# Splitting the probabilities and values of the second grouped attention loop into fp32r parts

**Trace summary.** One profiled execution on the slowest core, in us unless ns is written; L12 is line 12 of the kernel. 1 busy time (PEld: TensorE's weight loads), 2 busy tenths in 40 slices (PEclk: granted clock), 3 DMA queues, 4 the chain that ended last, 5 costly groups with the idle time before them and its releaser, 6 DMA issues.

```text
span 1533.4 us, 25763 instructions
## 1 busy us (share of the span) xinstructions
PE 1428.3 (93%) x7720; PEld 1215.8 (79%) x7720; DVE 935.9 (61%) x1846; ACT 597.1 (39%) x1301; POOL 788.9 (51%) x869
## 2 busy tenths in 40 slices
PE   7898789899999999999978999999999999999958
PEld 6555687688888888888767889888898989898845
DVE  7777785566665656657553574646556564656544
ACT  4774562433343433334223343434333343424311
POOL 2912353756556655655354563736464655646330
PEclk9999899999999999999999999999999999999978
DMA  4100351677777867777732664655647474746640
GB/s 157 49 1 15 137 179 56 216 255 233 247 227 251 262 215 239 241 247 250 240 111 82 204 220 152 201 168 171 199 146 230 135 234 141 235 132 211 194 129 28
DMA packets 200462, 269.85 MB, mean 176 GB/s; under 512 B 12594, under 2 KB 144050, under 8 KB 199890
## 3 DMA queue, kind: packets, MB, share of 16 engines
q1 hardware_dynamic: 200402, 269.12, 54.8%
HBM read 167.36 MB, written 101.71 MB: 175 GB/s over the span
## 4 chain that ended last, share of the span: by engine, by line
PE 79%; DVE 9%; issue 5%; ACT 3%; DMA 3%; POOL 1%; ACTq 0%; SPq 0%; POOLq 0%; DVEq 0%
PE bank L863 20%; PE bank L747 17%; PE bank L748 16%; PE bank L749 16%; PE bank L1882 3%; PE bank L1909 2%; PE bank L837 1%; DVE negm L1046 1%; DMA moved<-PR 1%; DMA PD<-moved 1%; ACT P L1562 1%; PE bank L1815 1%; PE bank L1788 1%; PE bank L1732 1%; POOL PR L1177 1%
## 5 line engine op out<-in xcount | busy, mean ns | idle before, releaser
L1177 POOL TENSOR_SCALAR PR<-PR,lrec 128x768 f32<-128x768 f32 x256 | 234.1, 915 | 448.4 <-DVE lrec L1059 448.4
L863 PE MATMUL bank<-PT,V 128*128 128x256 f32 x1536 | 364.2, 388 | 24.2 <-issue 23.4
L863 PEld LDWEIGHTS bank<-PT,V 128*128 128x128 f32 x1536 | 290.8, 195 | 64.1 <-issue 26.8
L1067 DVE STREAM_TRANSPOSE PT<-PD 128x768 f32<-128x768 f32 x256 | 248.4, 971 | 50.2 <-DMA PD<-moved 48.3
L953 ACT ACTIVATE PR<-bank,nmx,qsc 128x768 f32<-128x768 f32 x128 | 127.1, 993 | 291.2 <-DVE nmx L1051 287.2
L957 ACT ACTIVATE PR<-bank,negm 128x768 f32<-128x768 f32 x128 | 115.5, 902 | 253.5 <-DVE negm L1054 248.2
L747 PE MATMUL bank<-KTh,qTh 128*128 128x512 f32 (+1 forms) x512 | 187.5, 366 | 13.9 <-ACT PR L953 5.6
L748 PE MATMUL bank<-KTl,qTh 128*128 128x512 f32 (+1 forms) x512 | 173.1, 338 | 0.0
L749 PE MATMUL bank<-KTh,qTl 128*128 128x512 f32 (+1 forms) x512 | 172.7, 337 | 0.0
L1054 DVE TENSOR_REDUCE negm<-bank 128x1 f32<-128x768 f32 x128 | 121.3, 948 | 29.4 <-PE bank L749 27.1
L1046 DVE TENSOR_REDUCE negm<-bank 128x1 f32<-128x768 f32 x128 | 121.0, 946 | 15.7 <-PE bank L749 14.5
(11 more groups left out here) (255 smaller groups left out, 2989.0 us busy)
## 6 DMA issues: line engine op xcount, KB each, us to landing
moved<-PR SPq DMA_DIRECT2D x256, 384.0 KB, 2.9
PD<-moved SPq DMA_DIRECT2D x256, 384.0 KB, 3.6
WQraw<-in_wq SPq DMA_DIRECT2D x64, 256.0 KB, 3.9
WOraw<-in_wo SPq DMA_DIRECT2D x64, 256.0 KB, 4.1
WKVraw<-in_wkv SPq DMA_DIRECT2D x16, 512.0 KB, 4.6
GUraw<-in_gu SPq DMA_DIRECT2D x8, 896.0 KB, 5.2
WDraw<-in_wd SPq DMA_DIRECT2D x7, 512.0 KB, 3.3
C2raw<-in_ctx SPq DMA_DIRECT2D x1, 2048.0 KB, 10.7
```

The source lines that it names most:

```text
L863: ins = pe.matmul(m[:, 0:2 * P], V[:, base + k, :], PT[:, i % 2, k, :], start=(k == 0), stop=(k == KT6 - 1))
L1067: v.transpose(dst.rearrange("p k (c j) -> p c k j", c=4), PD[:, t % 4, :].rearrange("p (c k i) -> p c k i", c=4, i=32))\
L1177: pool.tensor_scalar(PR[:, t % 4, :], PR[:, t % 4, :], lrec[:, t % 4:t % 4 + 1], 1.0, ALU.mult, ALU.mult).then_inc(s.pn, 1)
```

**Old kernel.**

| what | value |
|---|---|
| time, median of 3 | 1533.01 us |
| profiled execution | 1535.21 us, span 1533.4 us, granted clock 0.975 |
| PE busy | 1428.3 us (93%) |
| DVE busy | 935.9 us (61%) |
| ACT busy | 597.1 us (39%) |
| POOL busy | 788.9 us (51%) |
| `bank<-PT,V` matmuls, both loops | x1536 records, 364.2 us busy |
| DVE `PT<-PD` transposes | x256, mean 971 ns |
| DVE `negm<-bank` maxima of the second loop | x128, mean 946 ns |
| ACT `PR<-bank` exponentials of the second loop | x128, mean 993 ns |

**Task.**

```python
x = x + L0_attn(norm(x)); x = x + L0_xattn(norm(x)); x = x + L0_ffn(norm(x))
x = x + L1_attn(norm(x))           # first grouped loop of the kernel (A4)
x = x + L1_xattn(norm(x), context) # second grouped loop (A5)
x = x + L1_ffn(norm(x))

def L1_xattn(latents, context):
    kv = concatenate([context, latents], axis=1)
    q = rms_norm(latents @ Wq, q_norm_w)      # per head of 128
    k = rms_norm(kv @ Wk, k_norm_w)
    v = kv @ Wv
    probs = softmax(q @ k.T / sqrt(128))      # float32
    return (probs @ v) @ Wo
```

**Modification.** In the second loop alone the turned probabilities PT are split into PTh (a copy on ScalarE) and PTl (a subtraction on VectorE), the values into Vh (ScalarE) and Vl (GpSimd), and each fp32 product becomes three fp32r products. The product of a pair comes one step later, and some steps of the plan are moved. The output weights are loaded into the place of their low parts, later in the pass, in both loops, and split in steps 12 to 15. A few semaphores are merged to make room for the new ones.

```diff
     for p in range(NQT // 2):
-        s = 2 * p + LAG + 2
+        s = 2 * p + pv_lag
...
-        WOraw = r("WOraw", [P, 2, D])
+        WOraw = [at(f"WOraw{i}", [P, D], F32, r.end + i * size([P, D], F32)) for i in range(REP)]
...
         A4 = attention(0, False, OwnSems(sem, "a4", False), a["wq1"], a["wkv1"], a["wo1"],
-                       2, 6, 2, (14, 2, 4, 10), (9, 11), XTh, XTl, cols4, wk4)
+                       2, 6, 2, (14, 2, 4, 10), (9, 11), LAG + 2, (5, 6, 6, 8), 6, XTh, XTl, cols4, wk4)
         A5 = attention(NKV, True, OwnSems(sem, "a5", True), a["wq2"], a["wkv2"], a["wo2"],
-                       12, 12, 4, (12, 1, 4, 8), (7, 9, 10, 10, 11, 12), XCh, XCl, cols5, wk5)
+                       12, 12, 4, (12, 1, 3, 7), (9, 9, 10, 10, 11, 12), LAG + 3,
+                       (6, 7, 8, 9), 7, XCh, XCl, cols5, wk5)
...
-                    pe.wait_ge(s.m_turned, NQT * G + 2 * i + 2)
+                    if A.split:
+                        pe.wait_ge(o.v_lo, G - A.g0 + 1)
+                        pe.wait_ge(o.p_lo, 8 * (G - A.g0) + i + 1)
+                    else:
+                        pe.wait_ge(s.m_turned, NQT * G + 2 * i + 2)
...
+                    if A.split:
+                        ins = three(pe, m[:, 0:2 * P],
+                                    [(Vh[:, base + k, :], Vl[:, base + k, :], PTh[:, i % 2, k, :],
+                                      PTl[:, i % 2, k, :]) for k in range(KT6)])
...
+            def high(g, p):
+                act.wait_ge(s.m_turned, NQT * g + 2 * p + 2)
+                wait(act, s.pv_done, 8 * g + p - 1)
+                act.activation(PTh[:, p % 2, :, :], PT[:, p % 2, :, :], ACT.Copy).then_inc(o.p_hi, 1)
...
                     if own:
                         exps(g, t)
+                    if A.split and t % 2 == 0:
+                        pair(kind, high, g, t // 2 - (LAG + 1) // 2)
...
+            def low_part(g, p):
+                v.wait_ge(o.p_hi, 8 * (g - A.g0) + p + 1)
+                v.tensor_tensor(PTl[:, p % 2, :, :], PT[:, p % 2, :, :],
+                                PTh[:, p % 2, :, :].bitcast(F32), ALU.subtract).then_inc(o.p_lo, 1)
...
                     if own:
                         maxes(g, t)
+                    if A.split and t % 2 == 1 and kind != "pro":
+                        pair(kind, low_part, g, (t - 1) // 2 - (LAG + 1) // 2)
...
+            def values_low(g):
+                wait_alone(s.v_copied, g + 1)
+                wait_alone(s.pv_done, 8 * g)
+                pool.tensor_tensor(Vl[:, :, :], KVraw[:, :, HD:2 * HD], Vh[:, :, :].bitcast(F32),
+                                   ALU.subtract).then_inc(o.v_lo, 1)
...
-                    if t in (9, 10, 11, 13):
-                        split_wo(g, (9, 10, 11, 13).index(t))
+                    if t >= 12:
+                        split_wo(g, t - 12)
+                    if A.split and t == 8:
+                        values_low(g)
...
-                            if (9, 11, 12, 12, 13, 14)[j] == t:
+                            if (11, 11, 12, 12, 13, 14)[j] == t:
                                 rms_keys(g + 1, j)
...
-                load_wo(sp, A, g, 0)
-                load_wo(sp, A, g, 1)
...
-                    if t == 9:
+                    if t == 10:
+                        load_wo(sp, A, g, 0)
+                        load_wo(sp, A, g, 1)
+                    if t == 12:
                         load_wo(sp, A, g, 2)
-                    if t == 10:
+                    if t == 13:
                         load_wo(sp, A, g, 3)
```

More of the change, by code:

```diff
@@ L132, in __init__ @@
         self.mraw = sem(f"{name}_mraw")
+        self.v_lo = sem(f"{name}_v_lo")
+        self.p_hi = sem(f"{name}_p_hi")
+        self.p_lo = sem(f"{name}_p_lo")
 class Attention:
@@ L139, with attention_plan @@
 LAG = 5
-VSTEP = 6
-WO_STEPS = (5, 6, 6, 8)
-def attention_plan(n_kv, n_ktr, q_steps, kv_steps, normed):
+def attention_plan(n_kv, n_ktr, q_steps, kv_steps, pv_lag, wo_steps, normed):
     early = {s: [] for s in range(NQT)}
@@ L165, in attention_plan @@
     for t in range(NT):
-        late[WO_STEPS[t]].append(("wo", t, -1))
+        late[wo_steps[t]].append(("wo", t, -1))
     for j, s in enumerate(kv_steps):
@@ L368, in build @@
         KVraw = r("KVraw", [P, 12, 2 * HD])
+        Vh = at("Vh", [P, 12, HD], F32R, r.end)
         V = r("V", [P, 12, HD])
-        WOraw = r("WOraw", [P, 2, D])
+        Vl = r("Vl", [P, 12, HD], F32R)
         WOh = [r(f"WOh{i}", [P, D], F32R) for i in range(REP)]
+        WOraw = [at(f"WOraw{i}", [P, D], F32, r.end + i * size([P, D], F32)) for i in range(REP)]
         WOl = [r(f"WOl{i}", [P, D], F32R) for i in range(REP)]
@@ L377, in build @@
         PD = r("PD", [P, 4, KEYS])
+        PTl = at("PTl", [P, 2, KT6, 2 * P], F32R, r.end)
         PT = r("PT", [P, 2, KT6, 2 * P])
+        PTh = r("PTh", [P, 2, KT6, 2 * P], F32R)
         assert r.end <= top, r.end
@@ L426, in build @@
         ln_st = sem("ln_st")
-        ln_var = sem("ln_var")
         ln_rstd = sem("ln_rstd")
@@ L508, in build @@
         g_done = sem("g_done")
-        gt_raw = sem("gt_raw")
         gt_done = sem("gt_done")
@@ L523, in attention @@
         def attention(g0, normed, own, wq, wkv, wo, n_kv_tiles, n_tiles, n_ktr, q_steps, kv_steps,
-                      xh, xl, q_cols, wcol):
+                      pv_lag, wo_steps, v_step, xh, xl, q_cols, wcol):
             A = Attention()
@@ L527, in attention @@
             A.wq, A.wkv, A.wo = wq, wkv, wo
-            A.plan = attention_plan(n_kv_tiles, n_ktr, q_steps, kv_steps, normed)
+            A.plan = attention_plan(n_kv_tiles, n_ktr, q_steps, kv_steps, pv_lag, wo_steps, normed)
+            A.v_step, A.split = v_step, normed
             A.n_kv, A.n_tiles, A.n_ktr, A.per_ktr = len(kv_steps), n_tiles, n_ktr, n_tiles // n_ktr
@@ L676, in norm_stats @@
             v.bn_stats(stats[:, t, :], X[:, t, :]).then_inc(ln_st, 1)
-            v.wait_ge(ln_st, 2 * n - 1)
+            v.wait_ge(ln_st, 3 * n - 2)
             v.bn_aggr(mv[:, t, :], stats[:, t, :]).then_inc(ln_st, 1)
-            v.wait_ge(ln_st, 2 * n)
-            v.tensor_scalar(var[:, t:t + 1], mv[:, t, 1:2], LN_EPS, None, ALU.add).then_inc(ln_var, 1)
+            v.wait_ge(ln_st, 3 * n - 1)
+            v.tensor_scalar(var[:, t:t + 1], mv[:, t, 1:2], LN_EPS, None, ALU.add).then_inc(ln_st, 1)
         def normalise(v, stage, t, done):
@@ L690, in norm_pool @@
             for t in range(NT):
-                pool.wait_ge(ln_var, 4 * NORM_BEFORE[stage] + t + 1)
+                pool.wait_ge(ln_st, 3 * (4 * NORM_BEFORE[stage] + t + 1))
                 pool.tensor_tensor(rstd[:, t:t + 1], var[:, t:t + 1], neghalf[:, 0:1], ALU.pow)\
@@ L768, in lagged, with pair @@
                 step(g - 1, NQT + t - LAG)
+        def pair(kind, step, g, p):
+            if p >= 0 and present(kind, 0):
+                step(g, p)
+            if p < 0 and present(kind, -1):
+                step(g - 1, NQT // 2 + p)
         def by_token(x, b):
@@ L858, in item @@
                     pe.wait_ge(s.v_copied, G + 1)
-                    pe.wait_ge(s.m_turned, NQT * G + 2 * i + 2)
+                    if A.split:
[3 more added lines that the diff above has]
+                        pe.wait_ge(s.m_turned, NQT * G + 2 * i + 2)
                     bank_free(kind, u, g)
                     base = KT6 * b if A.n_tiles > KT6 else 0
-                    for k in range(KT6):
-                        ins = pe.matmul(m[:, 0:2 * P], V[:, base + k, :], PT[:, i % 2, k, :],
-                                        start=(k == 0), stop=(k == KT6 - 1))
+                    if A.split:
+                        ins = three(pe, m[:, 0:2 * P],
+                                    [(Vh[:, base + k, :], Vl[:, base + k, :], PTh[:, i % 2, k, :],
+                                      PTl[:, i % 2, k, :]) for k in range(KT6)])
+                    else:
+                        for k in range(KT6):
+                            ins = pe.matmul(m[:, 0:2 * P], V[:, base + k, :], PT[:, i % 2, k, :],
+                                            start=(k == 0), stop=(k == KT6 - 1))
                     ins.then_inc(s.pv_done, 1)
@@ L924, in item @@
                     if i == 0:
+                        if A.split:
+                            wait(act, o.v_lo, G - A.g0)
                         wait(act, s.v_copied, G)
@@ L964, in body @@
                         item(kind, u, g)
-                    if own and t == VSTEP:
+                    if own and t == A.v_step:
                         wait(act, s.pv_done, 8 * g)
@@ L969, in body @@
                         for lo, hi, src in values(A, g):
-                            ins = act.activation(V[:, lo:hi, :], src, ACT.Copy)
+                            ins = act.activation((Vh if A.split else V)[:, lo:hi, :], src, ACT.Copy)
                         ins.then_inc(s.v_copied, 1)
@@ L1126, in split_wo @@
                     wait_alone(s.wo_done, NT * G)
```

(12 more changed lines are left out.)

**Effect.** Slower: a run takes 14.2% more time than it did.

The changed kernel takes 1750.99 us (median of 4 runs, 1748.24 to 1755.57) against 1532.87 us for the one before in the same measurement: ratio 1.142, interval 1.1389 to 1.1451. It is 218 us slower. The forecast was 1524 us.

The account below looks back on a forecast made before the run. TensorE was taken to set the pace of the second loop, about 80 us a pass; 27.5 us saved there less 18 us of new idle time gave about 9 us net, so 1524 us, range 1500 to 1553.

Parts of the forecast that it names:

- The later output weights and the low values on GpSimd have slack: Second loop: later loading of the output weights and the low values on GpSimd were taken to cost no time.
- The price of a wait: Second loop: TensorE idle 2 to 3 us a pass, about 18 us in all, counted as idle time only.
- VectorE's load in the light steps: Second loop, steps 13 to 5: over 30 us of VectorE work in order leaves TensorE idle 2 to 3 us a pass.
- light steps: Steps 13 to 5 of a second-loop pass, with about 28 us of TensorE work under the new plan.
- The saving on TensorE: Second loop: eighteen fp32r matmuls (2.16 us) replace six fp32 (2.59 us), saving 0.43 us a pair, 27.5 us in 8 passes.
- The strongest way to the other side: Second loop: light steps become VectorE's, GpSimd's late splits delay turned tiles; 48 us idle against 27.5, about 1553 us; slower 0.31.

**Why the prediction was wrong.**

The forecast was 1524 us, 27.5 us gained on TensorE less 18 us of new idle time in the second loop. The kernel took 1750.99 us against 1532.87, 218 us slower. The main cause is GpSimd's list of work, which the forecast waved through: what TensorE needs next was put there behind work that is not urgent. With the low values one step earlier, the keys ahead of the output weights' split, and VectorE's subtraction cut to a twelfth (which leaves most of the low part out of the result), 177 of the 218 us were gone (1573.74 us). Two of those three edits only change GpSimd's order, and singly they took off 54 and 62 us, the third 41; the two without the third were not run.

- **"The later output weights and the low values on GpSimd have slack": this step failed.** The move of the output weights alone, on the kernel before, took 1634.97 us, 102 us more. In steps 12 to 15 of the first loop GpSimd waits for a transfer that was issued only a step or two earlier, then splits, and only then scales the keys that TensorE must turn next. TensorE then stands still for up to 6.6 us a pass. Putting the keys first, with the same work and the same late transfers, brought that loop from 548.6 back to 489.9 us (494.8 before the change), and the kernel from 1750.99 to 1688.61 us. The low values of the second loop were badly placed too: GpSimd makes them in step 8 behind a normalisation, and TensorE wants them in step 8. It waited 4.4 to 4.5 us for them in seven passes and 6.5 us in the first; with the low values made in step 7 the kernel took 1697.15 us, 54 us less.

- **The price of a wait was its idle time: this step failed.** The sum took 2 to 3 us a pass as 2 to 3 us. In the trace, TensorE's granted clock is 0.50, 1.2 of its 2.4 GHz, for the 4.0 us that follow a wait of 3.4 us and for 2.7 us behind one of 4.5 us. A pair of eighteen products takes 2.25 us at full clock behind a short wait and 4.00 us at half. The Trainium skill (TensorE: Matmul & The Clock Gate, What's actually happening) says the throttled state is the default and activity lifts it; this trace agrees, with 0.50 behind the idle stretch and 1.00 from 1208 us on. The lower clock does not come behind every wait. The fourteen pairs behind waits of 0.36 to 1.67 us for the subtraction all took 2.23 to 2.25 us, and with the low values a step earlier one pair behind a wait of 3.44 us took 2.26. In the second loop TensorE was busy for 645.6 us where it had been for 620.5, though its work had shrunk: by an estimate about 47 us (25.1 measured more, and 22 that the products save at full clock, as below) went into the slower clock.

- **VectorE's load in the light steps: right in kind, too small, and part of it fell on GpSimd.** The forecast had 18 us of idle time from the subtraction. TensorE's waits for it are 45.5 us in the second loop, and cutting it to a twelfth gave back 41 us. Its waits for the exponential, which the forecast named beside it, are 2.0 us. The subtraction's length was well judged (1.855 us against 1.8), the ScalarE copy too (1.47 against 1.6), but not its place: in a wait of 3.43 us that the trace shows it began 1.88 us after the copy was done, behind an output tile's low part and a maximum in VectorE's own list. No run moved it. Not seen was that GpSimd's instructions beside it grow: the query scaling from 1019 to 1781 ns in the mean, the split of query weights from 622 to 1342; with the subtraction cut to a twelfth they were 1060 and 662. The Trainium skill (SBUF — State Buffer, Who interferes with whom) says a VectorE instruction with two inputs in SBUF contends with a GpSimd instruction that reads SBUF; the trace agrees, with a scaling of 2.51 us that began 0.21 us behind a subtraction, against 1.02 us before.

- **The saving on TensorE: right in kind, 22 us where 27.5 were forecast.** Eighteen fp32r matmuls take 2.15 us at full clock where they follow another product, with 2.16 forecast. The six fp32 ones take 2.50 us in the mean (2.40 to 2.68), not the 2.59 of the one pair that was read. That is 0.34 us a pair, 22 us for 64 pairs. It is there in the pairs that run at full clock, and is lost in the others: of 60 pairs of the second loop 27 take more than 2.3 us, up to 4.01. With the three edits together TensorE is busy 8.9 us less in this loop than before the change.

- **The moved steps by themselves** cost nothing: on the kernel before they gave 1533.63 us, ratio 1.000. So the plan's light steps, with little work for TensorE, are no loss as long as the products are fp32 and the output weights come early.

- **The strongest way to the other side** was put at 1553 us with GpSimd's late splits delaying the turned tiles. GpSimd was the right engine, but what came late were the keys and low values, on which TensorE waits directly, and the size was a tenth of what came.

By parts of the trace, the 215 us are 54 in the first loop (order of GpSimd's list, shown), 138 in the second (113 of them idle time of TensorE, 25 busy time), 7 between them and 15 in the tail. The move of the output weights alone makes the 7 and 5 of the 15. In the second, the moved weights alone make 31 us, the late low values 50, the subtraction 32, each measured by one edit; they don't add up to a plain sum, as a wait that is removed lets another stand in its place. With all three edits the second loop is still 22 us longer than before the change, and its largest wait is for the subtraction behind the ScalarE copy and a maximum (24.4 us). Whether that chain alone keeps the remaining loss, or the output weights' late transfer too, wasn't separated, nor were the other 10 us of the tail.

**What to carry to other kernels.**

When a change moves work to an engine that is idle on average, read that engine's list around the new work and ask which later item in it another engine waits for; 50% busy says nothing about order. Put what feeds the bound engine first and what is needed a pass later last; with that order alone the first loop here lost nothing, though the transfers stayed late. Price a new wait on TensorE at its length plus what the slower clock can take afterwards, and test such a change with its side moves made alone: here the side move cost 102 us.

**What the runs showed of the hardware.**

- Behind a wait of 3.43 us TensorE ran at half clock, and the same eighteen matmuls took 4.00 us, against 2.25 behind a wait of 0.79 us. When the low values were made a step earlier, the second loop lost 36 us of TensorE's idle time and 14 us of its busy time, 50 in all.
- The slowing of VectorE and GpSimd beside each other goes both ways in this trace. A scaling of four columns on GpSimd took 2.51 us beside a subtraction (1.02 before the change), and the subtraction, 1.75 us in the median, took 2.55 us in one place where GpSimd's split had begun 0.33 us ahead of it:

```profile
1272.06 1.27 POOL L1151 TENSOR_TENSOR WOl<-WOraw,WOh 128x512 fp32r<-128x512 f32 x1 [0.18 <-POOL WOh L1149]
```

```profile
1272.39 2.55 DVE L1105 TENSOR_TENSOR PTl<-PT,PTh 128x1536 fp32r<-128x1536 f32 x1
```
